# A ViT tower on one core: a new order of steps in the attention stage, and shorter ranks and k sums in the second stage

## Chip, cores, metric

The kernel runs on one core of a Trainium2 chip, in one launch. The metric is the time of an execution on the device in microseconds (us); each version is executed several times and the median counts. The engines: PE multiplies matrices (PEld is its loading of weights), DVE is the vector engine, ACT the scalar engine, POOL the third elementwise engine, SP the queue that issues the transfers (DMA). A profile is one further execution with the profiler on.

## What is computed

Inputs are 64 images of 3 x 224 x 224, cut into 14 x 14 patches of 16 x 16, that is 196 tokens of 64 channels per image. The reference, in short:

```python
h = tok(x)                               # patches @ W.T + b
h = h + attn0(layernorm(h))              # 8 heads, one shared k and v, softmax over 196 tokens, out projection
h = h + moe(layernorm(h))                # top 2 of 8 experts, relu, hidden 256
h = h + block(layernorm(h))              # layernorm, linear attention, + x, layernorm, gelu MLP, + fx
h = h + ffn(layernorm(h))                # router weight per token; the best 97 of 196 get a gelu MLP times weight
# linear attention in block, 8 heads, rank 4:
q = softmax(xm @ Wq, axis=-1); k = softmax(xm @ Wk, axis=-2)   # k: over the tokens
kv = einsum('bhnr,bhnd->bhrd', k, v); out = einsum('bhnr,bhrd->bhnd', q, kv) @ Wo + bo
```

Both top-k choices break ties by position: of equal values the earlier one wins.

## The kernel before

The work goes by pairs of images, 32 pairs. There are two stages, each with its own software pipeline over the pairs. The first stage does the patches and the softmax attention (attn0). The second does the experts (moe), the linear attention block and the ffn. `run_lagged` calls a body for i = 0 to 36. In the body, `at(lag, step, ...)` issues a step for pair i - lag, if that pair exists. Each engine has its own list of such steps, written out by hand, and works through it strictly in order; semaphores tie the lists together. So the order within a list, and where a list waits, sets the pace.

**First stage, steps on PE.** A pair has four units u (image m, half c of its tokens). `tok_part` multiplies the patches. `h0_turn` turns the result so that DVE can normalise it (`attn_stats`, then `attn_apply`; between the two POOL computes the root in `rstd_pow`). `turn_a` turns it back, `v_mm` and `g_mm` make v and the keys. `scores` (q = 0 to 7, half a unit each) makes scores in one of two slots of two banks; DVE takes the maximum (`neg_max`) and ACT the exponentials (`exps`). `scores` waits until the `exps` of the slot's last use are done (`free_slot`). `turn_probs` turns the probabilities, which DVE and ACT copy in turn (`store_probs`). `weigh_v` multiplies them with v, DVE stores (`store_pv`), `turn_ctx` turns back, DVE divides by the sums (`normalise`), and the result goes to memory and back (`write_ctx`, `read_ctx` on SP) into `out_proj` and `h1_turn`. SP also loads image rows (`load_x`); POOL spreads them for `tok_part` (`spread_x`, four copies per pair, the first after `attn_apply` of the pair before).

**Shapes on PE.** The stationary operand of a step takes one of four parts of the array, as its rows and columns are above 64 or not. Here they are called A to D: A, rows and columns above 64 (`turn_probs`, `turn_ctx`, `turn_a`, `h0_turn`, `h1_turn`); B, 64 rows, more than 64 columns (`scores`, `g_mm`); C, more than 64 rows, 64 columns (`tok_part`, `weigh_v`, `out_proj`); D, 64 by 64 (`v_mm`).

**Second stage, steps in question.** On DVE, once per pair: `rank_ties` marks for every token the earlier tokens of equal router weight (four instructions on 98 x 196), `rank_tokens` adds those of greater weight and sums (four instructions with an accumulator). `gate_scores` makes two 8 x 8 comparisons per token, greater (`above`) and equal (`tied`); POOL multiplies and adds them (`gate_ranks`), `gate_weights` sums. `k_norm` takes the reciprocal of the k sums and multiplies k by it (32 x 392); then PE turns k (`l1_kt`). `store_m` copies a small matrix, of which each row belongs to one k, from PSUM. The list on DVE runs, from `add_fx` on (which waits for `l1_attn` on PE): `add_fx`, `norm_stats` 5, `rank_ties`, `norm_apply` 4 and 5, `weigh` 0, `lo_l1` (which PE's `l1_k` waits for), `weigh` 1, `rank_tokens`, `k_max`, `norm_apply` 6, `q_shift`, `add_b2`, `lo_l2`, `k_norm`, `q_norm`, `lo_l3`, `lo_xm`, `weigh` 2, `store_k_t`, `weigh` 3, `gate_scores` and the rest. POOL adds up the experts (`sum_experts`) after `weigh`, and PE's `moe_out` waits for the last sum. PE's list runs from `l1_attn` to `l1_k`, `l1_q`, `l3_out`, `turn_xm`, `turn_l3`, `l2_in` 0, `l1_kt`, `ff2` 3, `gate_mm`, and on to `moe_out`.

Of the kernel before, what the change touches and what calls it, by code (L numbers as in the profile page):

```python
# [95 lines left out]
def vit_tower(nc, a, out):  # L96
    B = a["x"].shape[0]
    NP = B // 2
    with ExitStack() as ctx:
# [101 lines left out]
        tied = sb("tied", [CH, G, EXPERTS, EXPERTS])  # L201
# [23 lines left out]
        kmax, ksum, krec = sb("kmax", [32, 2]), sb("ksum", [32, 2]), sb("krec", [32, 2])  # L225
# [30 lines left out]
        sems("xm_t xm_hi xm_split gate_ready gate_link gate_rank gate_exp comb_ready comb_stored cb_ready cb_stored ff1_ready "  # L256
# [172 lines left out]
        def _(pool):  # L429
            k = 0  # L430
            for t, v in ((ident, 0.0), (ident2, 0.0), (tie_tok, 1.0), (tie_exp, 1.0), (half, -0.5), (eps, EPS), (pick, 0.0)):
                nc.gpsimd.memset(t[:], v).then_inc(S["consts_ready"], 1)
                k += 1
# [66 lines left out]
            def body1(i, live):  # L500
# [5 lines left out]
                at(1, spread_x, 3)  # L506
# [58 lines left out]
            def body(i, live):  # L565
# [1243 lines left out]
```

## Time and profile before

| | us |
|---|---|
| runs: median (lowest to highest of 3) | 1953.56 (1950.2 to 1954.52) |
| the profiled execution | 1950.02 |
| its span, first to last instruction | 1948.3 |
| mean granted clock of PE | 0.967 of full speed |

The profiled execution's time is 1.7 us above its span, the work around it. In the rows below, time counts from the first instruction. L12 is line 12 of the kernel. L605 is the helper of all plain matmuls, and L1313 that of all two-operand DVE instructions, so they are told apart by their operands. L767 is `turn_probs`, L811 `h1_turn`.

### The profile page before, as it was taken

How to read it: one execution, taken by the hardware profiler on the slowest of the kernel's cores; microseconds unless marked ns; L12 is line 12 of the kernel's file. 1: busy time of each engine (PE TensorE's matmuls, PEld its weight loads, DVE VectorE, ACT ScalarE, POOL GpSimd, SP SyncE). 2: the span in 40 equal slices, each digit the busy share in tenths (PEclk: the TensorE clock that was granted, in tenths of full speed). 3: DMA queues.
4: the chain of work that ended last, by engine and by line, in shares of the span. 5: the costliest groups of instructions: out<-in, count | busy, mean ns of one | idle time of the engine just before them, and what ended most of it. 6: DMA issues, size and time to landing. Idle time of an engine off the chain costs nothing.

```text
span 1948.3 us, 43171 instructions
## 1 busy us (share of the span) xinstructions
PE 1815.7 (93%) x14156; PEld 1267.8 (65%) x14156; DVE 1540.3 (79%) x5031; ACT 1336.0 (69%) x3834; POOL 1019.4 (52%) x1042
## 2 busy tenths in 40 slices
PE   3899999999999999999879999999999999999976
PEld 3566666666666666666546676766667677666755
DVE  6477677777767776777648999999999999999984
ACT  0576777676767767766646777777777777777752
POOL 3554454355445544544046666766666676666642
PEclk7799999999999999999989999999999999999985
DMA  7266545554655565453200000000000000000000
GB/s 109 46 115 118 110 97 114 110 107 97 120 111 101 107 115 112 97 115 85 80 2 1 4 5 5 4 6 5 4 6 6 5 4 5 6 4 5 6 5 7
DMA packets 138780, 105.20 MB, mean 54 GB/s; under 512 B 45184, under 2 KB 125888, under 8 KB 138560
## 3 DMA queue, kind: packets, MB, share of 16 engines
q1 hardware_dynamic: 131376, 101.32, 26.8%
q10 hardware_dynamic: 7184, 1.14, 0.6%
q8 instruction: 115, 1.88, 0.4%
q14 instruction: 105, 0.86, 0.2%
HBM read 70.31 MB, written 32.11 MB: 53 GB/s over the span
## 4 chain that ended last, share of the span: by engine, by line
PE 63%; DVE 26%; issue 4%; POOL 4%; ACTq 1%; ACT 1%; DMA 1%; POOLq 0%; DVEq 0%; SPq 0%
PE bank L605 46%; PE bank L767 11%; DVE prob_t L1433 4%; DVE prob_t L1656 4%; DVE x_parts L1313 3%; POOL prob L530 3%; PE bank L789 3%; DVE prob_t L1647 2%; DVE prob L1558 2%; DVE kl L1313 2%; DVE n L1433 1%; DVE ctx_sb L1313 1%; PE bank L719 1%; DVE st L1417 1%; ACTq L1097 1%
## 5 line engine op out<-in xcount | busy, mean ns | idle before, releaser
L1115 ACT ACTIVATE prob<-bank,nmax 98x196 f32<-98x196 f32 x1024 | 423.3, 430 | 76.4 <-DVE nmax L1448 54.3
L497 POOL COPY hid<-x_sb 64x1568 f32<-64x1568 f32 x128 | 390.3, 3050 | 139.4 <-DVE y_a L1433 105.5
L1199 ACT ACTIVATE hid<-bank,b_c 128x392 f32<-128x392 f32 x512 | 278.9, 584 | 98.2 <-PE bank L605 96.9
L1448 DVE TENSOR_REDUCE nmax<-bank 98x2 f32<-98x392 f32 x512 | 277.3, 558 | 85.2 <-PE bank L605 84.6
L767 PE MATMUL bank<-ident,prob 98*98 98x98 f32 x2048 | 246.1, 253 | 0.3 <-ACT prob L1115 0.3
L1126 ACT ACTIVATE prob_t<-bank 98x392 f32<-98x392 f32 x256 | 127.9, 500 | 171.8 <-PE bank L767 171.6
L767 PEld LDWEIGHTS bank<-ident,prob 98*98 98x98 f32 x2048 | 182.8, 127 | 78.5 <-issue 76.4
L605 PE MATMUL bank<-x_a,g_sb 64*98 64x196 f32 x2048 | 224.5, 343 | 2.5 <-ACT prob L1115 1.5
L1115 ACT ACTIVATION_READ_ACCUMULATOR prob<-bank,nmax 98x1 f32 x1024 | 216.6, 211 | 0.0
L1459 DVE COPY prob_t<-bank 98x392 f32<-98x392 f32 x256 | 142.9, 558 | 92.3 <-PE bank L767 88.7
L605 PE MATMUL bank<-x_parts,w_hi 128*128 128x392 f32 x512 | 197.8, 386 | 0.4 <-ACT hid L1199 0.3
L605 PE MATMUL bank<-hid,w_t 128*64 128x392 f32 x1024 | 196.8, 505 | 0.6 <-ACT hid L1199 0.6
L605 PE MATMUL bank<-prob_t,v_tok 98*64 98x392 f32 x1024 | 195.4, 502 | 1.1 <-DVE ctx_sb L1313 0.9
L605 PEld LDWEIGHTS bank<-x_a,g_sb 64*98 64x98 f32 x2048 | 156.1, 162 | 53.5 <-issue 26.9
L453 POOL TENSOR_TENSOR ve_a<-mv_a,eps 98x4 f32<-98x4 f32 x32 | 6.4, 201 | 345.7 <-DVE mv_a L1421 345.7
L605 PE MATMUL bank<-x_parts,w_lo 128*128 128x392 f32 x512 | 174.6, 341 | 0.0
L530 POOL TENSOR_TENSOR prob<-prob 128x392 f32<-128x392 f32 x96 | 107.5, 1120 | 126.6 <-DVE prob L1558 118.9
L455 POOL TENSOR_TENSOR rstd<-ve,half 98x4 f32<-98x4 f32 x128 | 133.1, 1040 | 10.0
L605 PEld LDWEIGHTS bank<-x_parts,w_hi 128*128 128x128 f32 x512 | 96.5, 189 | 50.8 <-issue 45.1
L1482 DVE COPY ctx_t<-bank 128x392 f32<-128x392 f32 x128 | 72.2, 564 | 58.2 <-PE bank L605 58.2
L605 PEld LDWEIGHTS bank<-prob_t,v_tok 98*64 98x64 f32 x1024 | 65.0, 136 | 64.3 <-issue 54.4
L605 PEld LDWEIGHTS bank<-hid,w_t 128*64 128x64 f32 x1024 | 62.1, 136 | 62.5 <-issue 53.0
(241 smaller groups left out, 3919.1 us busy)
## 6 DMA issues: line engine op xcount, KB each, us to landing
x_sb<-in_x_dram SPq DMA_DIRECT2D x192, 196.0 KB, 5.1
ctx_scratch<-ctx_sb SPq DMA_DIRECT2D x128, 196.0 KB
ctx_r<-ctx_scratch SPq DMA_DIRECT2D x64, 392.0 KB, 3.5
v_scratch<-v_lin SPq DMA_DIRECT2D x32, 98.0 KB, 2.2
v_tok<-v_scratch SPq DMA_DIRECT2D x64, 49.0 KB
out_dram<-ctx_sb SPq DMA_DIRECT2D x64, 49.0 KB
hid<-in_L_ffn_W_dram SPq DMA_DIRECT2D x1, 512.0 KB
hid<-in_L_ffn_W_dram ACTq DMA_DIRECT2D x1, 512.0 KB
```

The lines of the kernel that those rows point to most:

```text
L455: nc.gpsimd.tensor_tensor(rstd[n][:, :], ve[n][:, :], half[:, :], ALU.pow).then_inc(S[f"pow_{n}"], 1)
L497: nc.gpsimd.tensor_copy(dst, src[:, :, :, HALF_PX * half:HALF_PX * (half + 1)])\
L530: nc.gpsimd.tensor_tensor(prod[:, 0, :], prod[:, 0, :], prod[:, ep, :], ALU.add).then_inc(S["prod_sum"], 1)
L605: return nc.tensor.matmul(o, l, r, start=start, stop=stop)
L767: last = nc.tensor.transpose(bank[PT_BANK[t % 2]][0:CH, q * CH:(q + 1) * CH], p[:, 4 * hh + q, tc * CH:(tc + 1) * CH], ident[0:CH, 0:CH])
L1115: last = nc.scalar.activation(prob[c][0:CH, n * TOK:(n + 1) * TOK], bank[b][0:CH, i * TOK:(i + 1) * TOK], ACT.Exp, bias=nmax[c][:, n:n + 1 ...
L1126: nc.scalar.activation(prob_t[c][0:CH, q * 4 * CH:(q + 1) * 4 * CH], bank[6][0:CH, 0:4 * CH], ACT.Copy).then_inc(S["pt_act"], 1)
L1199: nc.scalar.activation(hid[:, ep % 2, q % 4, :], bank[q % 2][:, 0:PAIR], ACT.Relu, bias=b1_c[:, q:q + 1]).then_inc(S["relu_done"], 1)
L1313: return V.tensor_tensor(o, x, y, op)
L1433: last = V.tensor_scalar(o, x, mv[n][:, g, 0:1], rstd[n][:, g:g + 1], ALU.subtract, ALU.mult)
L1448: V.tensor_reduce(nmax[c][:, n:n + 3:2], bank[slot_banks("q", j, s // 2)[k % 2]][0:CH, 0:PAIR].rearrange("p (n t) -> p n t", n=2), AX_X, A ...
L1459: V.tensor_copy(prob_t[c][0:CH, q * 4 * CH:(q + 1) * 4 * CH], bank[1][0:CH, 0:4 * CH]).then_inc(S["pt_dve"], 1)
```

## The change

First stage: the lists of PE, ACT, DVE and SP are reordered. No step is added or removed; in PE's list the steps of one shape stand together more often, and the body begins at another place in the cycle. The fourth `spread_x` moves from the start of the next body to the end of its own, which is the same place in POOL's order.

Second stage: `tie_tok` and `tie_exp` now hold the negative of the smallest normal number where the other token or expert comes earlier, and 0 elsewhere. A difference of values is compared with that, so that one comparison counts greater and earlier equal ones. `rank_ties` disappears; the single pass stands in its place as `rank_tokens`, and only the choice (`select_tokens`, one instruction) stays at the old place. `gate_ranks` leaves POOL; DVE's second comparison takes its place, linked to the first by a wait for its completion. `k_norm` takes only reciprocals, into the partitions in which `store_m` scales the rows of the small matrix as it stores them. `l1_kt` waits for the exponentials of k (ACT) and for the first link of `q_shift` (DVE), no longer for `k_norm`. The diff, with the indentation cut and some lines without content left out:

```diff
+TIE = -float(np.finfo(np.float32).tiny)
...
-        kmax, ksum, krec = sb("kmax", [32, 2]), sb("ksum", [32, 2]), sb("krec", [32, 2])
+        kmax, ksum, krec = sb("kmax", [32, 2]), sb("ksum", [32, 2]), sb("krec", [64, 1])
@@ SP, first stage @@
+at(4, write_ctx, 3)
+at(3, write_ctx, 0)
+at(3, read_v, 1)
+at(2, write_v)
+at(2, read_v, 0)
 at(4, read_ctx, 1)
-at(3, write_ctx, 0)
-at(2, write_v)
-at(3, read_v, 1)
+at(0, load_x, 0)
 at(3, write_ctx, 1)
-at(0, load_x, 0)
-at(2, read_v, 0)
+at(0, load_x, 1)
 at(3, read_ctx, 0)
 at(3, write_ctx, 2)
-at(0, load_x, 1)
-at(3, write_ctx, 3)
@@ POOL @@
-for t, v in ((ident, 0.0), (ident2, 0.0), (tie_tok, 1.0), (tie_exp, 1.0), (half, -0.5), (eps, EPS), (pick, 0.0)):
+for t, v in ((ident, 0.0), (ident2, 0.0), (tie_tok, TIE), (tie_exp, TIE), (half, -0.5), (eps, EPS), (pick, 0.0)):
...
-at(1, spread_x, 3)
...
+at(0, spread_x, 3)
...
-
-def gate_ranks(j):
-
-    pool.wait_ge(S["gate_link"], GATE_LINKS * j + 5)
-    nc.gpsimd.tensor_tensor(tied[:, :, :, :], tied[:, :, :, :],
-                            tie_exp[:, :, :].unsqueeze(1).to_broadcast([CH, G, EXPERTS, EXPERTS]),
-                            ALU.mult).then_inc(S["gate_rank"], 1)
-    pool.wait_ge(S["gate_rank"], 2 * j + 1)
-    nc.gpsimd.tensor_tensor(above[:, :, :, :], above[:, :, :, :], tied[:, :, :, :],
-                            ALU.add).then_inc(S["gate_rank"], 1)
...
-    pool.wait_ge(S["l3_rank"], 9 * j + 9)
+    pool.wait_ge(S["l3_rank"], 5 * j + 5)
...
-at(0, gate_ranks)
@@ PE, first stage @@
+at(3, scores, 7)
+at(3, turn_ctx, 1)
+at(3, turn_probs, 3, 0)
 at(3, turn_probs, 3, 1)
+at(2, scores, 0)
+at(5, out_proj, 1)
 at(5, out_proj, 2)
+at(3, weigh_v, 2)
 at(5, out_proj, 3)
-at(3, weigh_v, 2)
-at(5, h1_turn)
 at(3, turn_probs, 3, 2)
 at(3, turn_probs, 3, 3)
 at(2, scores, 1)
 at(2, scores, 2)
 at(3, turn_ctx, 2)
+at(5, h1_turn)
+at(2, turn_probs, 0, 0)
+at(2, turn_probs, 0, 1)
 at(1, tok_part, 0, 2)
 at(1, tok_part, 2, 4)
 at(1, tok_part, 4, 6)
 at(1, tok_part, 6, 8)
-at(2, turn_probs, 0, 0)
-at(2, turn_probs, 0, 1)
+at(3, weigh_v, 3)
+at(2, turn_probs, 0, 2)
+at(2, turn_probs, 0, 3)
 at(1, h0_turn)
-at(3, weigh_v, 3)
+at(3, turn_ctx, 3)
 at(2, scores, 3)
-at(2, turn_probs, 0, 2)
-at(3, turn_ctx, 3)
-at(2, turn_probs, 0, 3)
 at(2, scores, 4)
 at(2, turn_probs, 1, 0)
+at(2, turn_probs, 1, 1)
 at(2, weigh_v, 0)
+at(2, scores, 5)
 at(1, turn_a)
-at(2, scores, 5)
-at(2, turn_probs, 1, 1)
+at(2, turn_probs, 1, 2)
+at(2, turn_probs, 1, 3)
 at(2, turn_ctx, 0)
-at(2, turn_probs, 1, 2)
 at(1, v_mm)
 at(1, g_mm, 0)
-at(2, turn_probs, 1, 3)
+at(2, scores, 6)
 at(2, turn_probs, 2, 0)
-at(2, scores, 6)
 at(2, turn_probs, 2, 1)
+at(4, out_proj, 0)
 at(2, weigh_v, 1)
-at(4, out_proj, 0)
-at(4, out_proj, 1)
 at(2, turn_probs, 2, 2)
 at(2, turn_probs, 2, 3)
 at(1, g_mm, 1)
-at(2, scores, 7)
-at(2, turn_ctx, 1)
-at(2, turn_probs, 3, 0)
-at(1, scores, 0)
@@ PE, second stage @@
 def l1_kt(j):
-    wait_apart(pe, S["pe_waits"], S["l1_klink"], KLINKS * (j + 1))
+    pe.wait_ge(S["l1_kexp"], j + 1)
+    pe.wait_ge(S["l1_qlink"], QLINKS * j + 1)
     for g in range(G):
         c, m = g // 2, g % 2
         last = nc.tensor.transpose(bank[5][0:CH, 128 + g * 32:128 + (g + 1) * 32],
@@ ACT, first stage @@
+at(3, exps, 1, 2)
+at(3, exps, 1, 3)
+at(3, exps, 2, 0)
+at(3, store_probs, 1, 1)
+at(3, exps, 2, 1)
+at(2, store_xt)
+at(3, exps, 2, 2)
+at(3, exps, 2, 3)
+at(3, store_probs, 1, 3)
+at(2, store_g, 0)
+at(2, store_g, 1)
+at(3, store_probs, 2, 1)
+at(3, exps, 3, 0)
+at(3, exps, 3, 1)
 at(2, store_g, 2)
 at(2, store_g, 3)
+at(3, store_probs, 2, 3)
+at(3, store_probs, 3, 1)
 at(3, exps, 3, 2)
 at(3, exps, 3, 3)
-at(3, store_probs, 3, 1)
 at(2, exps, 0, 0)
 at(2, exps, 0, 1)
 at(3, store_probs, 3, 3)
 at(5, store_h1)
 at(2, exps, 0, 2)
+at(2, store_probs, 0, 1)
 at(2, exps, 0, 3)
 at(2, exps, 1, 0)
+at(1, store_tok)
 at(2, exps, 1, 1)
-at(1, store_tok)
-at(2, store_probs, 0, 1)
 at(2, store_probs, 0, 3)
-at(2, exps, 1, 2)
-at(2, exps, 1, 3)
-at(2, exps, 2, 0)
-at(1, store_xt)
-at(2, exps, 2, 1)
-at(2, store_probs, 1, 1)
-at(2, exps, 2, 2)
-at(2, exps, 2, 3)
-at(2, store_probs, 1, 3)
-at(1, store_g, 0)
-at(1, store_g, 1)
-at(2, store_probs, 2, 1)
-at(2, exps, 3, 0)
-at(2, exps, 3, 1)
-at(2, store_probs, 2, 3)
...
-    at_least(act, S["l3_rank"], 9 * j)
+    at_least(act, S["l3_rank"], 5 * j)
@@ DVE, first stage @@
+at(3, store_probs, 2, 2)
+at(3, neg_max, 3, 2)
+at(3, normalise, 1)
+at(3, neg_max, 3, 3)
+at(2, neg_max, 0, 0)
+at(2, neg_max, 0, 1)
+at(3, store_probs, 3, 0)
+at(3, invert_sums, 3)
 at(3, store_pv, 2)
+at(5, add_attention)
 at(3, store_probs, 3, 2)
 at(2, neg_max, 0, 2)
-at(3, invert_sums, 3)
 at(2, neg_max, 0, 3)
 at(3, normalise, 2)
+at(2, store_probs, 0, 0)
 at(2, neg_max, 1, 0)
 at(2, neg_max, 1, 1)
-at(2, store_probs, 0, 0)
+at(3, store_pv, 3)
+at(2, store_probs, 0, 2)
 at(1, attn_stats)
-at(3, store_pv, 3)
+at(3, normalise, 3)
 at(2, neg_max, 1, 2)
-at(2, store_probs, 0, 2)
-at(3, normalise, 3)
 at(2, neg_max, 1, 3)
+at(2, neg_max, 2, 0)
+at(2, neg_max, 2, 1)
+at(2, invert_sums, 0)
 at(1, attn_apply)
-at(2, neg_max, 2, 0)
-at(2, invert_sums, 0)
 at(2, store_probs, 1, 0)
-at(2, neg_max, 2, 1)
 at(2, store_pv, 0)
 at(2, neg_max, 2, 2)
 at(2, neg_max, 2, 3)
+at(2, normalise, 0)
+at(1, store_v)
 at(2, store_probs, 1, 2)
-at(2, normalise, 0)
 at(2, invert_sums, 1)
-at(1, store_v)
 at(2, invert_sums, 2)
-at(2, store_probs, 2, 0)
 at(2, neg_max, 3, 0)
 at(2, neg_max, 3, 1)
+at(2, store_probs, 2, 0)
 at(2, store_pv, 1)
-at(2, store_probs, 2, 2)
-at(2, neg_max, 3, 2)
-at(2, normalise, 1)
-at(2, neg_max, 3, 3)
-at(1, neg_max, 0, 0)
-at(2, store_probs, 3, 0)
-at(4, add_attention)
-at(1, neg_max, 0, 1)
@@ DVE, second stage: gate_scores, gate_weights, k_norm, store_m, the ranks, the order @@
-    L.mark(tt(above[:, :, :, :], other, own, ALU.is_gt))
-    L.mark(tt(tied[:, :, :, :], other, own, ALU.is_equal))
+    L.link(tt(above[:, :, :, :], other, own, ALU.subtract))
+    L.mark(tt(above[:, :, :, :], above[:, :, :, :],
+              tie_exp[:, :, :].unsqueeze(1).to_broadcast([CH, G, EXPERTS, EXPERTS]), ALU.is_gt))
 def gate_weights(j):
     L = Links(dve, S["gate_link"], j, GATE_LINKS)
     L.k = 5
-    dve.wait_ge(S["gate_rank"], 2 * j + 2)
+    L.wait()
     L.link(V.tensor_reduce(rank_e[:, :, :], above[:, :, :, :], AX_X, ALU.add))
     dve.wait_ge(S["gate_exp"], j + 1)
     L.link(V.scalar_tensor_tensor(out=gexp[:, :, :], in0=rank_e[:, :, :], scalar=1.5, in1=gexp[:, :, :],
...
 def k_norm(j):
     dve.wait_ge(S["l1_kexp"], j + 1)
-    V.reciprocal(krec[:, :], ksum[:, :]).then_inc(S["l1_klink"], 1)
-    dve.wait_ge(S["l1_klink"], KLINKS * j + 2)
-    tt(kl[:, :, :], kl[:, :, :], krec[:, :].unsqueeze(2).to_broadcast([32, 2, TOK]),
-       ALU.mult).then_inc(S["l1_klink"], 1)
+    for m in range(2):
+        V.reciprocal(krec[32 * m:32 * m + 32, :], ksum[:, m:m + 1]).then_inc(S["l1_klink"], 1)
 qv = ql[:, :, :].rearrange("p (g n) r -> p g (n r)", g=G)
...
     dve.wait_ge(S["l1_mt"], j + 1)
     at_least(dve, S["l1_attn"], j)
+    dve.wait_ge(S["l1_klink"], KLINKS * (j + 1))
     for m in range(2):
-        V.tensor_copy(m_bd[32 * m:32 * m + 32, m, :],
-                      bank[5][32 * m:32 * m + 32, 384:384 + C]).then_inc(S["l1_mts"], 1)
-
-def rank_ties(j):
+        r = slice(32 * m, 32 * m + 32)
+        V.tensor_scalar(m_bd[r, m, :], bank[5][r, 384:384 + C], krec[r, 0:1], None,
+                        ALU.mult).then_inc(S["l1_mts"], 1)
+
+def rank_tokens(j):
     dve.wait_ge(S["l3_wis"], j + 1)
     for g in range(G):
         c, m = g // 2, g % 2
         V.scalar_tensor_tensor(out=tie_w[:, g, :], in0=w_b[:, m * TOK:(m + 1) * TOK], scalar=w_i[:, g:g + 1],
-                               in1=tie_tok[:, c, :], op0=ALU.is_equal, op1=ALU.mult)\
-            .then_inc(S["l3_rank"], 1)
-
-def rank_tokens(j):
-
-    for g in range(G):
-        c, m = g // 2, g % 2
-        dve.wait_ge(S["l3_rank"], 9 * j + g + 1)
-        V.scalar_tensor_tensor(out=tie_w[:, g, :], in0=w_b[:, m * TOK:(m + 1) * TOK], scalar=w_i[:, g:g + 1],
-                               in1=tie_w[:, g, :], op0=ALU.is_gt, op1=ALU.add,
+                               in1=tie_tok[:, c, :], op0=ALU.subtract, op1=ALU.is_gt,
                                accum_out=rank_w[:, g:g + 1]).then_inc(S["l3_rank"], 1)
-    dve.wait_ge(S["l3_rank"], 9 * j + 8)
+
+def select_tokens(j):
+
+    dve.wait_ge(S["l3_rank"], 5 * j + 4)
     at_least(dve, S["l3_mul"], j)
     V.scalar_tensor_tensor(out=w_sel[:, :], in0=rank_w[:, :], scalar=KEEP - 0.5, in1=w_i[:, :],
                            op0=ALU.is_lt, op1=ALU.mult).then_inc(S["l3_rank"], 1)
...
-at(5, rank_ties)
+at(5, rank_tokens)
...
-at(5, rank_tokens)
+at(5, select_tokens)
```

## Rows read from the trace of the kernel before

**Rows 1.** Windows: busy us (instructions) of each engine in two stretches, then clock, DMA.
```profile
90.00:950.00 860.00, 859.79 (x7430) 574.44 (x7432) 625.01 (x1524) 612.02 (x2419) 395.61 (x178) 1.00 0.54 106
...
1060.00:1860.00 800.00, 752.49 (x5467) 548.39 (x5464) 752.51 (x2938) 614.14 (x1150) 516.38 (x731) 1.00 0.02 5
```

**Rows 2.** Chain that ended last, first stage: start, us, line, instructions.
```profile
404.60 0.36 PE bank L811 x2
...
405.63 1.50 PE bank L605 x16
...
413.92 0.47 PE bank L767 x4
...
414.83 0.34 PE bank L767 x4
415.17 0.84 PE bank L605 x8
...
416.49 1.47 PE bank L605 x8
...
432.82 0.36 PE bank L811 x2
```

**Rows 3.** Timeline of DVE, first stage: start, us, instruction, [idle before].
```profile
411.65 0.63 DVE L1417 BATCH_NORM_STATS2 st_a<-bank 98x6 f32<-98x64 f32 x4
412.31 0.38 DVE L1421 BATCH_NORM_AGGREGATE mv_a<-st_a 98x2 f32<-98x6 f32 x4
413.13 0.57 DVE L1482 COPY ctx_t<-bank 128x392 f32<-128x392 f32 x1 [0.44 <-PE bank L605]
...
414.43 0.56 DVE L1459 COPY prob_t<-bank 98x392 f32<-98x392 f32 x1
414.93 0.69 DVE L1313 TENSOR_TENSOR ctx_sb<-bank,rsum 98x512 f32<-98x512 f32 x1
415.53 0.56 DVE L1448 TENSOR_REDUCE nmax<-bank 98x2 f32<-98x392 f32 x1
416.00 1.36 DVE L1433 TENSOR_SCALAR y_a<-bank,mv_a,rstd_a 98x128 f32<-98x128 f32 x4
```

**Rows 4.** Timeline of ACT, first stage: the first and last of four exponentials.
```profile
420.40 0.45 ACT L1115 ACTIVATE prob<-bank,nmax 98x196 f32<-98x196 f32 x1
...
421.60 0.47 ACT L1115 ACTIVATE prob<-bank,nmax 98x196 f32<-98x196 f32 x1
```

**Rows 5.** The page's groups: `spread_x`, busy, mean, idle before.
```profile
L497 POOL COPY hid<-x_sb 64x1568 f32<-64x1568 f32 x128 | 390.3, 3050 | 139.4 <-DVE y_a L1433 105.5
```

**Rows 6.** Chain that ended last, second stage.
```profile
1426.99 0.44 DVE ctx_sb L1313
...
1428.38 1.39 DVE prob_t L1647 x4
...
1441.02 1.10 DVE kl L1313
...
1455.49 0.44 DVE ctx_sb L1313
```

**Rows 7.** Waits of PE, whole span: us in total, times, longest.
```profile
PE bank L941 <- DVE kl L1313: 19.9, 29, 0.7
PE bank L605 <- DVE x_parts L1313: 18.4, 33, 1.2
...
PE bank L605 <- POOL prob L530: 12.2, 31, 1.2
```

**Rows 8.** Timeline of DVE, second stage: `rank_tokens`, its first two instructions.
```profile
1434.54 0.41 DVE L1656 SCALAR_TENSOR_TENSOR prob_t<-prob_t,w_i 98x196 f32<-98x196 f32 x1
...
1434.87 1.18 DVE L1656 SCALAR_TENSOR_TENSOR prob_t<-prob_t,w_i 98x196 f32<-98x196 f32 x1
```

**Rows 9.** Timeline of ACT, second stage: `q_exp`, which follows `k_exp` in ACT's list.
```profile
1439.78 0.31 ACT L1227 ACTIVATE ql<-ql 98x128 f32<-98x128 f32 x1 [0.50 <-DVE ql L1313]
```

**Rows 10.** Timeline of PE, second stage: `l1_kt`.
```profile
1442.18 0.38 PE L941 MATMUL bank<-ident,kl 32*98 32x32 f32 x4 [0.70 <-DVE kl L1313]
```

More of the change, by code:

```diff
@@ L200, in vit_tower @@
         above = sb("above", [CH, G, EXPERTS, EXPERTS])
-        tied = sb("tied", [CH, G, EXPERTS, EXPERTS])
         rank_e = sb("rank_e", [CH, G, EXPERTS])
@@ L255, in vit_tower @@
         sems("sp_waits pe_waits dve_waits")
-        sems("xm_t xm_hi xm_split gate_ready gate_link gate_rank gate_exp comb_ready comb_stored cb_ready cb_stored ff1_ready "
+        sems("xm_t xm_hi xm_split gate_ready gate_link gate_exp comb_ready comb_stored cb_ready cb_stored ff1_ready "
              "relu_done ff2_ready prod_done prod_sum moe_ready moe_added")
```

## The prediction, made before the result was known

> **What bounds the kernel now.** I read the windows first, because the two stages can have different limits. In the first stage PE is busy 859.8 of 860 us, DVE 625 and ACT 612, at the full clock (1.00). In the second stage PE and DVE are both busy 752.5 of 800 us, each 94% [rows 1]. So in the first stage only less work on PE helps, as long as DVE and ACT still deliver in time. In the second stage neither engine is full, and it matters who waits for whom.
>
> The chain of the first stage confirms it: it is PE alone, and it repeats. From one `h1_turn` (404.60) to the next (432.82) a pair takes 28.22 us [rows 2]; 860 / 28.22 = 30.5 pairs run at this pace. The second stage repeats too: from `add_fx` at 1426.99 to `add_fx` at 1455.49, 28.50 us [rows 6]. The waits of PE tell what is lost there. `l1_kt` waits for DVE's multiplication of k (19.9 us in 29 waits, 0.7 each), `l1_k` for `lo_l1` (18.4 in 33, some 0.55 each) and `moe_out` for POOL's last sum (12.2 in 31, mostly 0.35 to 0.4) [rows 7]. Together these are the 1.6 us per pair in which PE is not busy.
>
> **First stage: changes of shape.** What does a change cost? Four `turn_probs` matmuls take 0.47 us after a B step and 0.34 after an A step: 0.13 to enter A. `scores` take 1.50 us for 16 and 0.84 for 8 matmuls: 8 take 0.66, so 0.18 remain to enter B. `weigh_v` takes 1.47; its 8 matmuls of 392 columns are as much as 16 of the 196 of `scores`, 1.32, so 0.15 to enter C [rows 2]. Counting along the lists, the cycle of a pair before goes A C A B A C A C B A B A C A B A D B A B A C A B A B, 26 changes: 12 into A, 8 into B, 5 into C, 1 into D. The new one goes B A B C A B A C A B A C B A D B A C A (the last A is followed by `g_mm` 1, B, which joins `scores` 7 of the next body), 19 changes: 8, 6, 4 and 1. Saved are 4 x 0.13 + 2 x 0.18 + 0.15 = 1.03 us per pair. No matmul goes away.
>
> **Does the new order cause a wait?** I laid out the new list on PE back to back, with the pieces of rows 2 (0.34 for four turns of 98 columns and 0.44 estimated for 128 columns; 0.66 for `scores`; the entries above), and set DVE and ACT beside it. The only place where they come short is between `weigh_v` 3 and `scores` 6. PE's own way between the end of the one and the start of the other: 0.47 + 0.34 (`turn_probs` 0,2 and 0,3), 0.22 (`h0_turn`), 0.44 (`turn_ctx` 3), 0.84 + 0.66 (`scores` 3, 4), 0.47 + 0.34, 1.47 (`weigh_v` 0), 0.84 (`scores` 5), 0.47 (`turn_a`), 0.34 + 0.34, 0.44 (`turn_ctx` 0), 0.49 (`v_mm`), 0.84 (`g_mm` 0): 9.0 us. DVE's way, with steps that start some 0.08 us before the one ahead has ended: `store_pv` 3 0.53, `store_probs` 0.48, `attn_stats` 1.04, `normalise` 3 0.60, four `neg_max` of 0.47, `invert_sums` 0.11 (estimated, one small instruction), `attn_apply` 1.28, `store_probs` 0.48, `store_pv` 0 0.53, `neg_max` 2,2 0.56, together 7.5 [rows 3]. Then ACT's four exponentials, 1.67 from 420.40 to 422.07 [rows 4], and three handovers of 0.04: 9.3 us. `scores` 6 needs those exponentials, as its slot is the one of `scores` 5. So PE would wait 0.3 us there. Bounds: 0, if handovers and overlaps are better than I think, and 1.03 or more, if they are worse; I take 0.3. What is late next are `turn_probs` 2,0 and all that follows, but DVE and ACT have room there.
>
> The copies of `spread_x` (4 x 3.05 = 12.2 us) start after `attn_apply` as before, and POOL sat idle 139 us before 128 of them [rows 5], some 4 us per pair; in my layout they end about 4.5 us before `tok_part` wants them. If this cover were gone, PE would wait in front of `tok_part`. On SP, `write_v` and `read_v` 0 move in front of `read_ctx` 1 and `load_x`. `read_v` 0 waits for `write_v` to land and for `weigh_v` 1; `load_x` and two `read_ctx` stand behind it, and they come about half a pair's time later than they could. Their users (`spread_x`, `out_proj` 0) come more than 9 us later in the layout, so I cost the queue at nothing; the windows show the 16 DMA engines 54% busy [rows 1], and no bytes are added.
>
> Net: 1.03 - 0.3 = 0.73 us per pair, times 30.5: 22 us.
>
> **Second stage: DVE and POOL.** Removed: the old second rank pass, of which the first instruction took 0.41 us (the next starts 0.33 later), and the second 1.18 [rows 8], some 2.7 us in all, less 0.16 for the selection. The new single pass stands where the four of `rank_ties` took 1.39 [rows 6]. It has the same shape and two SBUF operands, and now an accumulator. The old pass with accumulator stepped by 0.33 to 0.35 when nothing disturbed it, 1.39 / 4 = 0.35 is the one without: I take 1.39 again. Bounds: 1.3 (four steps of 0.33) and 2.7 (the old disturbed pass).
>
> The Trainium skill (Vector Engine (DVE) Microarchitecture Reference, section "Points that are easy to get wrong") says that this kind of instruction with two non-bf16 SBUF sources runs at half throughput, since no port is left for the accumulator. If it is the accumulator that costs this, the new pass would take 2.8 us and the sum would be near 1938, that of the third rival below; by the 0.41 us that the trace shows for an instruction with accumulator [rows 8] it is 1899. The trace does not bear the rule out, so I go by the row.
>
> The 32 x 392 product (1.10 us [rows 6]) and one reciprocal become two small reciprocals; I estimate 0.3 for these (a step of some 0.15 each), so 1.0 is saved. The second comparison of `gate_scores` keeps its shape; its new link costs about 0.1. `store_m` scales where it copied, from the same PSUM tile: nothing, with a bound of 0.2 from each side. POOL loses two instructions. In sum DVE does some 3.5 us less per pair, from 26.8 busy (0.94 x 28.5) to 23.3. PE's 26.8 stay.
>
> **What becomes of the three waits.** (1) `l1_kt`: its new releasers are `k_exp` and the first link of `q_shift`. ACT runs `k_exp` before `q_exp`, and `q_exp` waits for the third link of `q_shift`; it starts at 1439.78 [rows 9]. PE came to `l1_kt` at 1442.18 - 0.70 = 1441.48 [rows 10]. Both are there 1.7 us ahead, so the wait goes; behind it in PE's list stand `ff2` 3 and `gate_mm`. (2) `moe_out`: PE comes 0.7 earlier, so the sum must come more than 1.05 earlier. DVE reaches `weigh` 2 some 3.5 us earlier by its own work, but `lo_l3` and `lo_xm` wait for copies on ACT that follow PE's turns; counting from these it is about 1.6 earlier. This wait goes too. (3) `l1_k` stays. It waits for the way on DVE from `add_fx` to `lo_l1`, which starts when PE ends `l1_attn` and contains the rank pass of 1.39, unchanged. So 19.9 + 12.2 = 32 us of waits go [rows 7]; I count 31, as the longest (1.2, before the pipeline is full) has other causes.
>
> **Sum.** 22 + 31 = 53 us from the profiled 1950.0: 1897. This execution was the fastest of those shown; the three runs lie 0.2 to 4.5 above it, their median 3.5. I add 2: 1899 us.
>
> **Rivals.**
> - *Better than that* (0.10): no wait at `scores` 6, 1.03 x 30.5 = 31, and `lo_l1` comes early enough, 18 more: 1952 - 31 - 31 - 18 = 1872. For it: DVE has room elsewhere. Against it: `add_fx` still waits for PE.
> - *The first stage gives nothing* (0.12): the wait at `scores` 6 takes all of the 1.03. 1952 - 31 = 1921. For it: the two ways, 9.0 and 9.3, are the closest race in the layout.
> - *The rank pass becomes slow* (0.07): it takes the 2.7 of the old second pass, 1.3 more on the way to `lo_l1`, against 1.05 gained at the other two waits. 0.25 x 31 = 8 lost, 1952 - 22 + 8 = 1938. Against it: the undisturbed 0.41. The skill's rule above would lead here.
> - *Slower* (0.06): DVE's way from `weigh_v` 3 to `scores` 6 is much longer than I think. It decides at 1.03 + 31 / 30.5 = 2.05 us of waiting per pair, a way of 11.05. At 12 us, PE waits 3.0: 1952 + (3.0 - 1.03) x 30.5 - 31 = 1981. For it: DVE works through this stretch without a gap, in order, and every late PE step there is passed on. Against it: 1.7 us of error in 9.3, all from rows.
> - *No change* (0.03): the wait takes some 2 us, and the gains cancel.
>
> **How the numbers follow.** My forecast has 0.62, with a range of its own of 1885 to 1912. Range for 8 in 10: from the first rival, 1873, to beyond the second, 1926; that leaves out the third, the slower ones and a part of the first, less than 0.2. About 0.2% (4 us) is what a measurement can tell. Faster: 0.62 + 0.10 + 0.12 + 0.07 = 0.91; same 0.03; slower 0.06.
>
> **What would show it.** In the profile after: a pair of the first stage in 27.5 us (27.2 without a wait), PE busy there a little under 100%, and if it waits, for ACT's `prob` at `scores` or `g_mm`. In the second stage a pair in 27.45, no wait at `l1_kt`, none at `moe_out`, 0.5 left at `l1_k`; four rank instructions in some 1.4 us; DVE's busy share near 85%. Wrong I am if `scores` 6, or another step of the new order, waits 1 us or more, if the rank pass takes over 2 us, or if a wait for ACT takes the place of the one at `l1_kt`.

## The result, and the profile after

The changed kernel takes 1893.93 us (median; 1893.21 to 1895.79) against 1953.25 for the one before: a ratio of 0.970, with a 95% interval of 0.9683 to 0.9717. The prediction was 1899. The profiled execution of after is 1893.48 us with a span of 1891.7.

The windows of after, second stage: busy us (instructions) of PE, PEld, DVE, ACT and POOL, then clock, DMA.

```profile
1060.00:1780.00 720.00, 705.98 (x5195) 520.37 (x5195) 642.57 (x2706) 582.16 (x1092) 453.84 (x645) 1.00 0.02 5
```

PE is now busy 98% (94% in [rows 1]). DVE is busy 89%, so 24.1 us of a pair of 27.0, where it was 26.8 of 28.5.

The chain that ended last, first stage, for [rows 2]: start, us, line, instructions.

```profile
400.65 0.22 PE bank L800 x2
...
414.83 0.09 issue
...
428.22 0.22 PE bank L800 x2
```

From `h1_turn` to `h1_turn` it is 27.57 us, 0.65 less than the 28.22 of [rows 2]. The chain is still PE alone, except for 0.09 us ahead of `scores` 6 (414.91).

The waits of PE in the second stage (1060 to 1780 us), for [rows 7]: us in total, times, longest.

```profile
PE bank L594 <- DVE x_parts L1303: 13.9, 27, 0.5
PE bank L594 <- POOL prob L520: 0.4, 1, 0.4
```

The wait at `l1_kt` is gone, that at `moe_out` is left once, and `l1_k` waits as before.

Timelines of PE, second stage: start, us, instruction, [idle before], after and then before. They show the five joints at which the text below measures; `l1_kt` of before is in [rows 10].

```profile
1398.27 0.53 PE L708 MATMUL bank<-ident,prob_t 98*128 98x98 f32 x4
1399.31 0.36 PE L594 MATMUL bank<-x_parts,wqk_hi 128*32 128x392 f32 x1 [0.52 <-DVE x_parts L1303]
...
1405.40 0.84 PE L708 MATMUL bank<-ident,prob_t 98*128 98x98 f32 x8
1406.02 0.42 PE L594 MATMUL bank<-x_parts,m_hi 128*128 128x392 f32 x1
...
1406.54 0.38 PE L931 MATMUL bank<-ident,kl 32*98 32x32 f32 x4
1406.85 1.54 PE L594 MATMUL bank<-hid,w_t 128*64 128x392 f32 x8
1408.32 0.25 PE L594 MATMUL bank<-wg_hi,x_parts 128*98 128x8 f32 x1
...
1410.52 0.61 PE L594 MATMUL bank<-k_t,n 98*65 98x32 f32 x8
1411.12 0.91 PE L594 MATMUL bank<-ident,prob 128*98 128x64 f32 x8
```
```profile
1440.09 0.84 PE L719 MATMUL bank<-ident,prob_t 98*128 98x98 f32 x8
1440.86 0.45 PE L605 MATMUL bank<-x_parts,m_hi 128*128 128x392 f32 x1
...
1442.48 1.54 PE L605 MATMUL bank<-hid,w_t 128*64 128x392 f32 x8
1444.17 0.25 PE L605 MATMUL bank<-wg_hi,x_parts 128*98 128x8 f32 x1
...
1446.35 0.61 PE L605 MATMUL bank<-k_t,n 98*65 98x32 f32 x8
1447.31 0.91 PE L605 MATMUL bank<-ident,prob 128*98 128x64 f32 x8 [0.35 <-POOL prob L530]
```

**Where the 1.50 us of a pair came from.** I measured from the start of one step to the start of the next, since the records of neighbouring matmuls overlap, so that a short hold shows as less overlap and not as idle time: the eight turns ahead of `l2_in` 0 last 0.84 in both kernels, and `l2_in` 0 starts 0.77 after their start in before and 0.62 in after. The joints: (a) four turns, then `l1_k`; (b) eight turns, then `l2_in` 0; (c) `l2_in` 0 to `l1_kt`; (d) `ff2` 3 to `gate_mm`; (e) `l1_g`, the step ahead of `moe_out` in PE's list, to `moe_out`. A pair is measured from `l1_mt`, the turn of the small matrix, to the next `l1_mt`. In us, from the timelines of PE, each the same to within 0.02 in nearly every pair of the steady stretch:

| kernel | a | b | c | d | e | pair |
|---|---|---|---|---|---|---|
| before | 1.05 | 0.77 | 1.32 | 1.69 | 0.96 | 28.50 |
| after | 1.04 | 0.62 | 0.52 | 1.47 | 0.60 | 27.00 |
| single pass alone | 1.04 | 0.62 | 0.54 | 1.47 | 0.60 | 27.02 |
| folded k sums alone | 1.04 | 0.77 | 0.55 | 1.63 | 0.96 | 27.65 |
| rank split | 0.28 | 0.96 | 0.55 | 1.62 | 0.96 | 27.10 |
| rank in the gap | 0.28 | 0.62 | 0.54 | 1.47 | 0.92 | 26.56 |
| and `weigh` earlier | 0.28 | 0.62 | 0.54 | 1.47 | 0.44 | 26.07 |

Between before and after, (c) gave 0.80, the wait of 0.70 at `l1_kt` and a restart of 0.1, and (e) gave 0.36, the wait at `moe_out`. (b) and (d) gave 0.15 and 0.22, though no view lists a wait there. They were waits for DVE all the same. The timeline of DVE, before, `lo_l2` and then `lo_l3` with `lo_xm`:

```profile
1440.23 0.57 DVE L1313 TENSOR_TENSOR x_parts<-bank,x_parts 64x392 fp32r<-64x392 f32 x1
...
1443.06 1.05 DVE L1313 TENSOR_TENSOR x_parts<-bank,x_parts 64x392 fp32r<-64x392 f32 x2
```

`l2_in` 0 and `gate_mm` start 0.06 us after these end (1440.80 and 1440.86, 1444.11 and 1444.17); in after DVE has ended them 1.55 and 0.47 us ahead (1404.47 and 1406.02, 1407.85 and 1408.32).

### The profile page after: what moved, and what is told of

It is laid out like the page before. It is cut to its first block, busy times and chain, and to the rows that moved or that the text cites. A ratio compares the mean times of both kernels' runs of the same rounds, so it can differ in the third digit from the quotient of the medians.

```text
span 1891.7 us, 43012 instructions
## 1 busy us (share of the span) xinstructions
PE 1790.1 (95%) x14156; PEld 1275.7 (67%) x14156; DVE 1433.2 (76%) x4903; ACT 1322.1 (70%) x3834; POOL 975.9 (52%) x978
## 4 chain that ended last, share of the span: by engine, by line
PE 84%; DVE 9%; ACT 2%; issue 2%; ACTq 1%; DMA 1%; POOL 1%; DVEq 0%; POOLq 0%; SPq 0%
PE bank L594 66%; PE bank L756 10%; PE bank L778 3%; DVE prob_t L1423 3%; PE bank L708 2%; DVE x_parts L1303 1%; DVE n L1423 1%; ACTq L1087 1%; DVE prob L1548 1%; ACT prob L1200 1%; PE bank L875 1%; DMA br_b<-in_L_ffn_br_dram 1%; PE bank L997 0%; PE bank L931 0%; ACT prob L1105 0%
## 5 line engine op out<-in xcount | busy, mean ns | idle before, releaser
L1438 DVE TENSOR_REDUCE nmax<-bank 98x2 f32<-98x392 f32 x512 | 264.6, 558 | 99.3 <-PE bank L594 99.2
L756 PEld LDWEIGHTS bank<-ident,prob 98*98 98x98 f32 x2048 | 178.9, 128 | 70.3 <-issue 35.8
L756 PE MATMUL bank<-ident,prob 98*98 98x98 f32 x2048 | 222.4, 252 | 0.9 <-DVE prob_t L1449 0.6
L1105 ACT ACTIVATION_READ_ACCUMULATOR prob<-bank,nmax 98x1 f32 x1024 | 222.7, 217 | 0.0
L594 PE MATMUL bank<-x_a,g_sb 64*98 64x196 f32 x2048 | 216.7, 340 | 6.1 <-ACT prob L1105 2.6
L1423 DVE TENSOR_SCALAR prob_t<-ctx_sb,mv,rstd 98x128 f32<-98x128 f32 x256 | 112.2, 496 | 1.0 <-POOL rstd L455 1.0
L594 PEld LDWEIGHTS bank<-prob_t,v_tok 98*64 98x64 f32 x1024 | 70.2, 136 | 57.7 <-issue 49.3
```

The costliest lines, as they stand in the source:

```text
L594: return nc.tensor.matmul(o, l, r, start=start, stop=stop)
L756: last = nc.tensor.transpose(bank[PT_BANK[t % 2]][0:CH, q * CH:(q + 1) * CH], p[:, 4 * hh + q, tc * CH:(tc + 1) * CH], ident[0:CH, 0:CH])
L1105: last = nc.scalar.activation(prob[c][0:CH, n * TOK:(n + 1) * TOK], bank[b][0:CH, i * TOK:(i + 1) * TOK], ACT.Exp, bias=nmax[c][:, n:n + 1 ...
L1423: last = V.tensor_scalar(o, x, mv[n][:, g, 0:1], rstd[n][:, g:g + 1], ALU.subtract, ALU.mult)
L1438: V.tensor_reduce(nmax[c][:, n:n + 3:2], bank[slot_banks("q", j, s // 2)[k % 2]][0:CH, 0:PAIR].rearrange("p (n t) -> p n t", n=2), AX_X, A ...
```

## The experiments

All times are medians; the ratio is to the kernel before on the same chip (for after it is 0.970). Periods are those of the profiled run, first stage (`h1_turn` to `h1_turn`) and second (`l1_mt` to `l1_mt`).

| kernel | us | ratio (95%) | stage 1 | stage 2 |
|---|---|---|---|---|
| first stage alone | 1936.2 | 0.9908 (0.9893 to 0.9923) | 27.56 | 28.50 |
| single pass alone | 1911.4 | 0.9784 (0.9768 to 0.9800) | 28.22 | 27.02 |
| folded k sums alone | 1929.4 | 0.9868 (0.9854 to 0.9883) | 28.22 | 27.65 |
| expert ranks alone | 1958.7 | 1.0019 (1.0010 to 1.0028) | 28.22 | 28.49 |
| first stage + single pass | 1891.8 | 0.9684 (0.9671 to 0.9697) | 27.56 | 27.03 |
| after, changes added inside | 1897.7 | 0.9706 (0.9693 to 0.9719) | 27.75 | 27.00 |
| after, changes added outside | 1902.8 | 0.9727 (0.9714 to 0.9740) | 27.85 | 27.02 |
| after, `weigh_v` 3 first | 1908.1 | 0.9762 (0.9749 to 0.9776) | 28.01 | 27.02 |
| after, half of `attn_apply` | 1892.1 | 0.9681 (0.9668 to 0.9694) | 27.41 | 27.01 |
| after, rank split | 1892.7 | 0.9683 (0.9670 to 0.9696) | 27.57 | 27.10 |
| after, rank in the gap | 1879.4 | 0.9617 (0.9604 to 0.9631) | 27.56 | 26.56 |
| and `weigh` earlier | 1866.7 | 0.9548 (0.9535 to 0.9561) | 27.56 | 26.07 |

### The parts of the change, one at a time

Each is the kernel before with only those lines of the change that belong to the part. My theory was that the edits of the second stage stand in for each other, against the rival that each has a share of its own, as the prediction had counted.

> The kernel before with the new order of steps in the attention stage alone. By the periods of the two traces (28.22 us before, 27.57 us after, a pair of heads, 30.5 of them): 0.65 x 30.5 = 20 us less, about 1933 us, with a period of 27.57 in the first stage and 28.50 unchanged in the second. Rival: the order of steps only moves work into the second stage's start, and less than 10 us stays: 1943 or more.

The expectation says a pair of heads; it is of images. The period fell to 27.56 and the second stage's stayed at 28.50. The gain is 17.5 us by the medians and 18.6 to its last `h1_turn` (978.21 to 959.64), a little under the 20 expected.

> The kernel before with the single pass over token ranks alone; the k sums keep their product and the expert ranks their old form. Theory (the edits of the second stage stand in for each other): VectorE's some 2.5 us less a pair bring every late tile of the pair forward, so that the waits at l1_kt, moe_out, l2_in and the gate product all shrink, and nearly the whole 1.5 us a pair comes: 35 to 40 us less, 1913 to 1918 us. Rival (each edit gives its own share): the wait at l1_kt belongs to the k sums' own link and stays 0.5 or more, so that 0.7 us a pair comes at most: 20 us less, about 1933 us.

The theory held, and the gain is a little above its 35 to 40: 42 us, with every joint within 0.02 of the whole change. The waits of PE in the second stage of this kernel:

```profile
PE bank L606 <- DVE x_parts L1314: 13.4, 26, 0.5
PE bank L606 <- POOL prob L531: 0.3, 1, 0.3
PE bank L942 <- DVE kl L1314: 0.2, 1, 0.2
```

The product of k is still there, and nobody waits for it: it takes 0.97 us from 1451.57, and `l1_kt` starts at 1453.33. In before it ended at 1442.12 and `l1_kt` started at 1442.18.

> The kernel before with the k sums folded into the store of the k product, and the token ranks in two passes as before. Theory (substitutes): the wait at l1_kt goes with its restart (0.79 us), the product of 0.06 too, and the chain behind it is 1.1 us earlier, so that moe_out and the gate product gain part of theirs: 1.0 to 1.2 us a pair, 28 to 33 us less, 1920 to 1925 us; its gain and that of the single pass alone add up to clearly more than the 37 us of both. Rival (each its share): 0.8 us a pair, 22 us, about 1931 us, and the two gains add up to 37 to 42 us.

A gain of 24 us, 0.85 a pair, from (c) and a little of (d). In size this is the rival's; but the two gains add up to 66 us, where the second stage of the whole change, which has both, gives 37 (first to last `l1_mt`, below) to 42 (after against the first stage alone, 1936.2 to 1893.9). So they do stand in for each other. The waits show what the folded sums don't reach:

```profile
PE bank L605 <- DVE x_parts L1314: 12.9, 25, 0.5
PE bank L605 <- POOL prob L530: 9.1, 26, 0.4
```

> The kernel before with the leaner ranks of experts alone. Theory: they end ahead of what TensorE waits for, so the period of 28.50 stays, and the time is the one before within 4 us: 1949 to 1955 us. Rival: POOL's comparisons stood in the way of the sums that x_parts and moe_out wait for, and 0.3 us a pair comes: 8 us or more less, under 1946 us.

The periods are those of before, so the theory's reason held, but the median is 5 us above that of before and out of the expected range. The profiled run, 1954.5, is the second lowest of the ten; in it the first interval of the second stage is 3.2 us longer, at half the clock (last section). In the ten runs the time goes with the mean granted clock, from 1952.85 us at 0.965 to 1960.05 at 0.960. So I put the 5 us down to the clock; this is argued, as there is one trace.

> The kernel before with two parts of the change, the new order of the first stage and the single pass over token ranks; the k sums keep their product, and the expert ranks their old form. Theory (the single pass alone has brought all late tiles of the second stage forward, the other two edits work on what is no longer waited for): periods of 27.57 and 27.02 us, the time of the whole change, 1892 to 1898 us. Rival (the folded k sums, which alone gave 0.85 us a pair, still give a part of it beside the pass): 0.2 us a pair or more is missing, 1900 us or more.

The theory held: with two parts of the change its whole gain is there, and all joints within 0.02.

### The first stage: price and waits

`turn_probs` 1, 0 ahead of `scores` 4; and, in another kernel, `out_proj` 3 behind the turns 3, 2:

```diff
-                at(2, scores, 4)
                 at(2, turn_probs, 1, 0)
+                at(2, scores, 4)
```
```diff
-                at(5, out_proj, 3)
                 at(3, turn_probs, 3, 2)
+                at(5, out_proj, 3)
```

> The changed kernel with the turns of probabilities 1, 0 put ahead of the fourth scores, so that TensorE changes its tiling two times more between weigh_v 3 and scores 6. Theory: TensorE waits 0.34 us at scores 6 (0.09 and a refilling 0.25) for VectorE and ScalarE, and two changes worth 0.31 us more are hidden in it: no change, 1892 to 1896 us. Rival: no wait is there and each change of tiling costs its price: 0.31 x 30.5 = 9.5 us more, about 1903 us.

> The changed kernel with the fourth out_proj put behind the turns of probabilities 3, 2, so that TensorE changes its tiling two times more in a stretch in which it waits for nobody. Theory: it costs its price, 0.28 to 0.31 us x 30.5 = 8.5 to 9.5 us more, about 1903 us. Rival: changes of tiling are not what the first stage's gain came from, and the time stays within 2 us of the changed kernel's 1894 us.

Outside, two changes of shape cost 0.28 us a pair; the prediction's prices of 0.13 and 0.15, for a step into A and one into C, say the same. Inside, they cost 0.19 where the prices (0.13 into A, 0.18 into B) say 0.31: 0.12 were hidden, neither all nor nothing. The timeline of PE shows where. After:

```profile
405.59 0.88 PE L756 MATMUL bank<-ident,prob 98*98 98x98 f32 x8
...
411.68 0.56 PE L708 MATMUL bank<-ident,y_a 98*128 98x98 f32 x4
412.20 0.85 PE L756 MATMUL bank<-ident,prob 98*98 98x98 f32 x8
...
413.90 0.93 PE L594 MATMUL bank<-x_a,a_w 64*128 64x392 f32 x4
```

With the changes added inside:

```profile
413.68 0.56 PE L708 MATMUL bank<-ident,y_a 98*128 98x98 f32 x4
414.07 0.85 PE L756 MATMUL bank<-ident,prob 98*98 98x98 f32 x8
...
415.77 0.93 PE L594 MATMUL bank<-x_a,a_w 64*128 64x392 f32 x4
416.79 0.91 PE L594 MATMUL bank<-x_a,g_sb 64*98 64x196 f32 x8
```

From `turn_a` to the turns behind it PE takes 0.39 inside, and 0.52 after. So in the changed kernel these turns wait 0.13 us, and it was this wait that hid a part of the price. They need the bank from which DVE copies the turned probabilities 1, 0, a copy that stands behind `attn_apply` in DVE's list. In the timeline of DVE, after, it ends at 412.06, 0.14 before they start:

```profile
411.50 0.56 DVE L1449 COPY prob_t<-bank 98x392 f32<-98x392 f32 x1
```

The loss at `scores` 6 didn't shrink. From `g_mm` 0 to `scores` 6 PE takes 1.01 after (413.90 to 414.91) and 1.02 inside; where the same step meets no wait (`g_mm` 1, 419.18 to 419.94) it takes 0.76. The 0.25 lost is a wait for ACT's last exponential: the timeline of ACT, after, and inside:

```profile
414.55 0.21 ACT L1105 ACTIVATION_READ_ACCUMULATOR prob<-bank,nmax 98x1 f32 x1
```
```profile
416.43 0.21 ACT L1105 ACTIVATION_READ_ACCUMULATOR prob<-bank,nmax 98x1 f32 x1
```

`scores` 6 starts 0.15 us after the end of this record in both (414.76 and 414.91; 416.64 and 416.79), and 0.14 to 0.15 in the next two kernels.

`weigh_v` 3 ahead of all four `tok_part` (the expectation says the second), `h0_turn` straight behind them, `attn_stats` ahead of a store:

> The changed kernel with weigh_v 3 put ahead of the second token part and VectorE's statistics of the attention ahead of the store of probabilities that waits least: VectorE is to be ready earlier for scores 6. Theory: TensorE's wait there (0.34 us with its restart) shrinks by some 0.18 us: 0.18 x 30.5 = 5.5 us less, about 1888 us. Rival: TensorE alone sets the first stage's period of 27.57 us, and nothing comes: 1893 to 1896 us.

The theory failed: 0.44 us a pair more. The experiment brought a wait of its own, of 0.51. `h0_turn` now came before ACT had stored what it turns:

```profile
415.38 0.43 PE L700 MATMUL bank<-ident,h_t 128*98 128x128 f32 x2 [0.51 <-ACT h_t L1131]
```

In after, `weigh_v` 3 and the turns stood between and covered this operand of `h0_turn`. Nothing follows from it for `scores` 6.

In the next kernel DVE leaves half of `attn_apply` out from the second pair on:

```diff
-                for g in range(G):
+                for g in range(2 if n == "a" and j > 0 else G):
```

> The changed kernel, but from the second pair on VectorE normalises two of the four token groups in attn_apply and leaves the other two out: 0.62 us less on VectorE's way from weigh_v 3 to scores 6, and nothing else changed. Theory: TensorE loses 0.25 us at scores 6 and 0.13 at the turns of probabilities behind turn_a, both to VectorE and ScalarE: the first stage's period falls from 27.57 to 27.2 us, 0.35 x 30.5 = 11 us less than the changed kernel, about 1883 us. Rival: TensorE itself sets the 27.57, the period stays, 1892 to 1896 us.

The period fell by 0.16, less than half of what the theory expected; the median says the same within its scatter. The wait behind `turn_a` went, as DVE's copy now ends at 409.67:

```profile
409.93 0.56 PE L708 MATMUL bank<-ident,y_a 98*128 98x98 f32 x4
410.33 0.84 PE L756 MATMUL bank<-ident,prob 98*98 98x98 f32 x8
...
412.01 0.93 PE L594 MATMUL bank<-x_a,a_w 64*128 64x392 f32 x4
413.00 0.91 PE L594 MATMUL bank<-x_a,g_sb 64*98 64x196 f32 x8
```

The one at `scores` 6 stayed, 0.99 against 0.76: ACT now works without a gap from 407.10 until that exponential is done at 412.86, so it sets the way. DVE and ACT are about equally late there (in after, DVE's maximum ends at 413.00, and ACT is free for the exponentials at 412.99), and work taken off DVE alone doesn't free the place. Work taken off ACT alone wasn't tried.

### What is left in the second stage

Two of the pass's four instructions moved behind `weigh` 1, ahead of the choice of tokens:

```diff
-                at(5, rank_tokens)
+                at(5, rank_tokens, 0, 2)
 ...
                 at(1, weigh, 1)
+                at(5, rank_tokens, 2, 4)
                 at(5, select_tokens)
```

> The changed kernel with two of the four instructions of the single pass of token ranks moved behind the softmax of k, ahead of the choice of tokens. Theory: what is left of the second stage's waits, 0.52 us a pair at l1_k for x_parts, goes through VectorE's own chain, which the pass lengthens by 1.35 us; 0.69 us of it taken off that chain ends the wait: 0.5 x 28 = 14 us less, about 1880 us. Rival: the wait at l1_k is ScalarE's and POOL's, and VectorE only comes before them by accident: nothing comes, or the moved instructions make the next product late, 1894 us or more.

The wait at `l1_k` did end, joint (a) 1.04 to 0.28, so it is DVE's chain through the pass. The chain lost more than the 0.69 us of two instructions, though. `norm_apply` 5, behind the pass, now runs ahead of two additions of POOL and not beside them; in DVE's timelines, after and then rank split:

```profile
1396.04 2.08 DVE L1423 TENSOR_SCALAR prob_t<-ctx_sb,mv,rstd 98x128 f32<-98x128 f32 x4
```
```profile
1423.38 1.12 DVE L1423 TENSOR_SCALAR prob_t<-ctx_sb,mv,rstd 98x128 f32<-98x128 f32 x4
```

From `add_fx` on, DVE ends `weigh` 0 by 1.66 us earlier, and 0.96 of that is time beside POOL. But nothing came of it: (b), (d) and (e) took 0.85 back. The timelines of DVE and POOL tell why.

```profile
1427.05 2.11 DVE L1638 SCALAR_TENSOR_TENSOR prob_t<-prob_t,w_i,tie_tok 98x196 f32<-98x196 f32 x1
...
1429.10 0.88 DVE L1638 SCALAR_TENSOR_TENSOR prob_t<-prob_t,w_i,tie_tok 98x196 f32<-98x196 f32 x1
```
```profile
1426.79 1.19 POOL L477 TENSOR_TENSOR prob_t<-centred,rstd_m 98x256 f32<-98x256 f32 x2
1427.93 1.02 POOL L520 TENSOR_TENSOR prob<-prob 128x392 f32<-128x392 f32 x1
1428.91 0.84 POOL L543 TENSOR_TENSOR x3b<-x,bo_b 98x256 f32<-98x256 f32 x1
```

Beside POOL's work, which ends at 1429.75, the two instructions take 2.11 and 0.88 us; at their old place each took 0.42. So I moved them, with the choice, to where POOL stands idle:

```diff
                 at(2, q_shift)
+                at(5, rank_tokens, 2, 4)
+                at(5, select_tokens)
                 at(5, add_b2)
```

> The changed kernel with two of the four instructions of the single pass, and the choice of tokens, moved behind the shift of q, a stretch in which POOL stands idle and VectorE has 0.83 us of idle time ahead of lo_xm. Theory: the wait at l1_k goes as in the first split, and since the two instructions take 0.35 us each there and not 2.1 and 0.9, the wait at moe_out does not come back: 0.4 to 0.5 us a pair less, a period of 26.5 to 26.6, 1893 - 13 = 1880 us. Rival: VectorE is the bound of the second stage by now (88% busy, the rest pinned to copies of ScalarE), and the work moved is late at lo_l2 or the weighing: the period stays within 0.15 of 27.0, 1890 to 1896 us.

The theory held, 26.56 us a pair and 1879.4 us in all. The instructions, in DVE's timeline, and the one wait that PE has left in this stage:

```profile
1399.40 0.42 DVE L1638 SCALAR_TENSOR_TENSOR prob_t<-prob_t,w_i,tie_tok 98x196 f32<-98x196 f32 x1
...
1399.75 0.42 DVE L1638 SCALAR_TENSOR_TENSOR prob_t<-prob_t,w_i,tie_tok 98x196 f32<-98x196 f32 x1
```
```profile
PE bank L594 <- POOL prob L520: 8.1, 26, 0.3
```

I took that wait to come from two sums on POOL back to back, 2.41 us, since both weighings end together. On top of the last kernel:

```diff
+                at(2, weigh, 2)
                 at(3, k_norm)
-                at(3, q_norm)
                 at(5, lo_l3)
                 at(1, lo_xm)
-                at(2, weigh, 2)
-                at(3, store_k_t)
                 at(2, weigh, 3)
+                at(3, store_k_t)
+                at(3, q_norm)
```

> The kernel with the pass split into POOL's idle stretch, and on VectorE weigh 2 put ahead of k_norm, weigh 3 and the store of k ahead of q_norm. Theory: what is left of waits in the second stage is 0.31 us a pair at moe_out for POOL's last two sums, which run back to back in 2.41 us because both weighings come together; with weigh 2 some 2 us earlier the first sum is out of the way, the wait goes with its 0.05 of refilling: a period of 26.2 us, 0.36 x 28 = 10 us less than 1879, about 1869 us. Rival: VectorE has no idle time left there and sets the pace; q_norm or the scores of the gate, now later, are waited for instead: a period of 26.5 or more, 1877 us or more.

Better than expected: 26.07 us a pair, 1866.7 us. Joint (e) fell to 0.44, by 0.48 and not 0.36. The windows of PE in the second stage:

```profile
1060.00:1750.00 690.00, 690.00 (x5163) 1.00 0.02 5
```

No idle time of PE shows there any more, and every joint is at the lowest value of the table or within 0.02 of it. This version beats the changed kernel by 1.6% (0.9548 to 0.970) and was the best of all.

## Why the prediction held, point by point

- **Shapes.** The prices held: 0.28 us for two changes outside. The Trainium skill (TensorEngine Tiling (Array Packing), section "Key Properties") says that a change of mode drains the engine; the traces agree in that each change has a price, 0.13 to 0.18 us.
- **The wait of 0.3 at `scores` 6.** It is there, 0.25 us. The two ways that I laid out were right, too: from `turn_probs` 0, 2 (405.59) to `scores` 6 (414.91) are 9.32 us, where I had 9.3 by DVE and ACT, and without its two waits PE takes 8.94, where I had 9.0. The second wait, 0.13 behind `turn_a`, I hadn't seen. 1.03 - 0.25 - 0.13 = 0.65, the gain measured, against 0.73. To the end of the first stage this made 19.4 us (last `h1_turn` at 978.21 and 958.78), against 22.
- **SP's queue and `spread_x` at nothing.** PE shows no wait for either between 90 and 950 us.
- **The pass at 1.39.** Four instructions, start to start, take 1.35:

```profile
1393.67 0.39 DVE L1638 SCALAR_TENSOR_TENSOR prob_t<-prob_t,w_i,tie_tok 98x196 f32<-98x196 f32 x1
...
1394.67 0.42 DVE L1638 SCALAR_TENSOR_TENSOR prob_t<-prob_t,w_i,tie_tok 98x196 f32<-98x196 f32 x1
...
1395.02 1.11 DVE L1423 TENSOR_SCALAR n<-x,mv,rstd 98x128 f32<-98x128 f32 x4
```

  With the accumulator they are no slower than the 1.39 without it [rows 6]. The rule that I weighed against this (the Trainium skill, Vector Engine (DVE) Microarchitecture Reference, "Points that are easy to get wrong"), halved throughput, does not show here as a cost of the accumulator: the measurement decides. Whether both forms run below some faster rate no run here tells.
- **3.5 us less on DVE.** By its busy share it was 2.7 (26.8 to 24.1), and the share is 89%, not 85. Some 0.5 of the 0.8 that are missing is `norm_apply` 6, which now stands beside POOL's additions and takes 1.58 us (from 1400.98), where it took 1.10 (from 1437.80); another 0.1 is `store_m`, which I had at nothing, 0.58 for 0.46. The sum of the forecast didn't rest on it, as the three waits were judged one by one.
- **The three waits.** `l1_kt` and `moe_out` went and `l1_k` stayed, as predicted. But the reason given for `l1_kt`, its new releasers, was not needed: the pass alone ends that wait, and beside the pass the folded k sums and the shorter expert ranks gave nothing.
- **The term that was mis-sized: 31 us for the second stage.** I took the waits listed in [rows 7] for all that PE loses. A pair gained 1.50 and not 1.05. The difference is joints (b) and (d), 0.37 together, and the restart of 0.1. Over the 27 regular intervals this makes 40.5 us. From first to last `l1_mt` it is 36.8 (872.9 to 836.1), since the first interval lost 3.3 to a half clock. 19.4 + 36.8, and 0.4 at the edges, are the 56.6 us between the two spans; predicted were 53. That these lie so close is in part luck: 2.6 us too much for the first stage and the 3.3 of the half clock stand against 9.5 too little for the second. The other 1.5 us between 1899 and 1893.9 are the 2 that I added for the median, which here lies 0.45 above the profiled execution.

What stays open: whether the first stage would reach 27.2 us with both waits gone. Relief for DVE and ACT together wasn't tried.

## What to carry to other kernels

Measure what an engine loses from start to start at each joint and compare it with the same step elsewhere; listed waits were 1.05 of 1.50 us here. When several edits shorten one engine's list ahead of several waits, run each alone before keeping all: two of the four parts made the whole gain here. And when a wait goes, look at what stands beside the work that you moved: the same two instructions at three places gave 27.00, 27.10 and 26.56 us.

## What the runs showed of the hardware

**DVE beside POOL.** An instruction of DVE with two SBUF inputs took 0.42 us with no addition of POOL beside it and up to 2.11 beside POOL's additions; with `weigh` 2 earlier, the second comparison of the gate fell from 1.12 to 0.43. The Trainium skill (Advanced Engine Details and Errata, section "GPSIMD Details") says that the two engines share a read and a write interface and conflict when DVE has two SBUF inputs; the traces agree. `weigh`, with one of its inputs in PSUM, takes 0.61 to 0.63 us with and without POOL's additions. An instruction with both inputs in SBUF is not slowed, but held until POOL is done: the two of the rank split end some 0.22 us after additions of POOL end (1428.95 and 1429.75), and so do all 254 lengthened ones of 98 x 196 between 1080 and 1800 us in the 14 traces. One that starts ahead of the addition is not lengthened (0.41 us from 1434.54 in before, where an addition of POOL starts at 1434.70). `norm_apply`, which reads one tensor, is held as well (2.08 and 1.12 above). A profile counts the held time as busy.

**A half clock at the start of the second stage.** In the changed kernel PE ran at a granted clock of 0.51 (1.2 GHz) for some 7 us from the first `l1_mt`; with the folded k sums alone, at 1.00. The windows of PE, after:

```profile
1014.27:1021.27 7.00, 7.00 (x22) 0.51 0.00 0
```

and with the folded k sums alone:

```profile
1035.19:1042.19 7.00, 7.00 (x38) 1.00 0.01 2
```

It came in 7 of the 14 profiled runs and made the first interval between two `l1_mt` 26.3 to 26.9 us long, and not 23.2 to 23.4. The kernels with the expert ranks alone (half clock) and the folded k sums alone (full) had the same waits of PE in the 32 us ahead of it, 0.46, 0.79, about 0.55, 0.45, 0.15, 0.35 and 0.72 us; the second had one more, of 0.40, 43 us ahead. So these kernels don't tell what decides it. It is 3 us that no edit here explains.
